# Attention product as 64x64 array tiles over two output banks

## The edit

The values are kept once per row, without zeroed parts, with each block of 64 keys on both halves of the partitions. `p_sb` holds both groups of a half side by side, so that a transpose takes 64 keys of two groups at once; the six transposes of a half go into two banks (`bank_op`), and one copy takes all 768 columns. `attend` is twelve products of 64 keys by 64 features by 128 columns, on four quarters of the array, that write the same two banks. `transpose_p` of a half waits for `split_o` of the half before. The opening has 12 filler transposes in place of 4, and the lists of calls of TensorE, ScalarE, VectorE and GpSimd are in a new order (two pieces of TensorE's are shown).

```diff
-        v = sb("v", [P, B, 3, P])
+        v = sb("v", [P, B, 2, DH])
...
-        p_sb = sb("p_sb", [P, 2, PW])
-        pt = sb("pt", [P, G, PW])
+        p_sb = sb("p_sb", [P, 2, 2, 3, 2, HALF])
+        pt = sb("pt", [P, 2, 2, PW])
...
-        bank_p = psum("bank_p")
         bank_q01 = ctx.enter_context(nc.psum_tensor("bank_q01", [P, 2, 512], F32))
         bank_q = [bank_q01[:, 0, :], bank_q01[:, 1, :]]
-        bank_o = psum("bank_o")
+        bank_op = ctx.enter_context(nc.psum_tensor("bank_op", [P, 2, 512], F32))
+        bank_o = bank_op[:, 0, :]
...
             def normalise(n, g):
 
                 pool.wait_ge(rden_ready[g], n + 1)
-                wait(pool, pt_psum[other(g)], since_other(g, n))
-                of, to, r = p_raw[:, g % 2, :], p_sb[:, g % 2, :], rden[:, HG * g:HG * (g + 1)].unsqueeze(2)
-                pool.tensor_tensor(to[:, 0:2 * P].rearrange("p (e j) -> p e j", e=2), low_blocks(of)[:, :, 2:LOW],
-                                   r[:, 0:2, :].broadcast_to([P, 2, P]), ALU.mult)
-                pool.tensor_tensor(to[:, 2 * P:PW].rearrange("p (e j) -> p e j", e=2), up_blocks(of)[:, :, 2:UP],
+                wait(pool, pt_psum[g // 2], n)
+                of, r = p_raw[:, g % 2, :], rden[:, HG * g:HG * (g + 1)].unsqueeze(2)
+                to = p_sb[:, g // 2, :, :, g % 2, :]
+                pool.tensor_tensor(to[:, :, 0:2, :], low_blocks(of)[:, :, 2:LOW].rearrange("p e (b j) -> p e b j", b=2),
+                                   r[:, 0:2, :].unsqueeze(3).broadcast_to([P, 2, 2, HALF]), ALU.mult)
+                pool.tensor_tensor(to[:, :, 2, :], up_blocks(of)[:, :, 2:UP],
                                    r[:, 2:4, :].broadcast_to([P, 2, HALF]), ALU.mult).then_inc(p_ready[g], 1)
 
...
-            def copy_p(n, g):
-
-                act.wait_ge(pt_psum[g], n + 1)
-                wait(act, pv_psum[g // 2], n)
-                act.activation(pt[:, g, :], bank_p[:, 0:PW], ACT.Copy).then_inc(pt_ready[g], 1)
+            def copy_p(n, half):
+
+                act.wait_ge(pt_psum[half], n + 1)
+                wait(act, pv_psum[half], n)
+                act.activation(pt[:, half, :, :], bank_op[:, :, 0:PW], ACT.Copy).then_inc(pt_ready[half], 1)
 
             def split_o(n, half):
 
                 act.wait_ge(pv_psum[half], n + 1)
                 wait(act, wo_half[half], n)
-                act.activation(ot_h[:, 4 * half:4 * half + 4, :], bank_o[:, :].rearrange("p (c t) -> p c t", c=4),
+                act.activation(ot_h[:, 4 * half:4 * half + 4, :].rearrange("p (g r) t -> p g (r t)", g=2), bank_op[:, :, 0:2 * P],
                                ACT.Identity, bias=null_v_col).then_inc(ot_h_ready[half], 1)
 
             def net_tanh(layer, transposed, bank):
...
                 base = null_v.unsqueeze(1).broadcast_to([P, 2, DH])
-                for half in range(2):
-                    cols = slice(half * DH, (half + 1) * DH)
-                    dve.tensor_tensor(to[:, :, half, cols], of, base, ALU.subtract)
-                for half in range(2):
-                    r = slice(half * DH, (half + 1) * DH)
-                    last = dve.tensor_tensor(to[r, :, 2, r], of[0:HALF, :, :], base[0:HALF, :, :], ALU.subtract)
+                for keys in range(2):
+                    for half in range(2):
+                        k, r = slice(keys * HALF, (keys + 1) * HALF), slice(half * HALF, (half + 1) * HALF)
+                        last = dve.tensor_tensor(to[r, :, keys, :], of[k, :, :], base[k, :, :], ALU.subtract)
                 last.then_inc(v_ready_of_pair, 1)
...
-                dve.scalar_tensor_tensor(out=ot_l[:, cs, :], in0=bank_o[:, :].rearrange("p (c t) -> p c t", c=4),
-                                         scalar=null_v_col, in1=ot_h[:, cs, :].bitcast(F32),
+                hi, lo = (t[:, cs, :].rearrange("p (g r) t -> p g (r t)", g=2) for t in (ot_h, ot_l))
+                dve.scalar_tensor_tensor(out=lo, in0=bank_op[:, :, 0:2 * P], scalar=null_v_col, in1=hi.bitcast(F32),
                                          op0=ALU.add, op1=ALU.subtract).then_inc(ot_ready[half], 1)
...
-                    pe.transpose(bank_p[:, 0:P], ident[:, :], ident[:, :])
+                    pe.transpose(bank_op[:, 1, 0:P], ident[:, :], ident[:, :])
...
-            def transpose_p(n, g):
-
-                pe.wait_ge(p_ready[g], n + 1)
-                wait(pe, pt_ready[(g + 3) % G], n if g == 0 else n + 1)
-                for k in range(PW // P):
-                    cols = slice(k * P, (k + 1) * P)
-                    last = pe.transpose(bank_p[:, cols], p_sb[:, g % 2, cols], ident[:, :])
-                last.then_inc(pt_psum[g], 1)
-
-            def attend(n, half):
-
-                pe.wait_ge(pt_ready[2 * half + 1], n + 1)
-                pe.wait_ge(pt_ready[2 * half], n + 1)
-                pe.wait_ge(v_ready_of_pair, pair_of(n) + 1)
+            def transpose_p(n, half):
+
+                pe.wait_ge(p_ready[2 * half + 1], n + 1)
+                pe.wait_ge(p_ready[2 * half], n + 1)
                 wait(pe, ot_ready[1 - half], n + half)
                 if n == 0 and half == 0:
                     pe.wait_ge(net_step, SILU1)
-                gs = slice(2 * half, 2 * half + 2)
-                o = bank_o[:, :].rearrange("p (g r u i) -> p g r u i", g=2, r=2, u=2)
-
-                up = pt[:, gs, 2 * P:PW].rearrange("p g (r i) -> p g r i", r=2)
-                pe.matmul(o[:, :, :, 0, :], v[:, row_of(n), 2, :], up, start=True, stop=True)
                 for e in range(2):
-                    r, cols = slice(e * DH, (e + 1) * DH), slice(e * P, (e + 1) * P)
-                    p = pt[:, gs, cols].rearrange("p g (r i) -> p g r i", r=2)
-                    last = pe.matmul(o[r, :, :, 1, :], v[:, row_of(n), e, r], p, start=True, stop=True)
+                    for b in range(3):
+                        last = pe.transpose(bank_op[:, e, b * P:(b + 1) * P],
+                                            p_sb[:, half, e, b, :, :].rearrange("p g j -> p (g j)"), ident[:, :])
+                last.then_inc(pt_psum[half], 1)
+
+            def attend(n, half):
+
+                pe.wait_ge(pt_ready[half], n + 1)
+                pe.wait_ge(v_ready_of_pair, pair_of(n) + 1)
+                for b, (keys, u) in enumerate(((0, 1), (1, 1), (0, 0))):
+                    for g in range(2):
+                        k = slice(g * HALF, (g + 1) * HALF)
+                        for e in range(2):
+                            o = bank_op[e * DH:(e + 1) * DH, g, 0:2 * P].rearrange("p (r u i) -> p r u i", r=2, u=2)
+                            p = pt[k, half, e, b * P:(b + 1) * P].rearrange("p (r i) -> p r i", r=2)
+                            last = pe.matmul(o[:, :, u, :], v[k, row_of(n), keys, :], p, start=(b != 1), stop=(b != 0))
                 last.then_inc(pv_psum[half], 1)
...
             transpose_x(1)
             net_positions()
-            idle(4)
+            idle(12)
             project_first_keys_values()
             project_first_queries()
             project_queries(0, 0, 1)
             project_queries(0, 1, 0)
             project_queries(0, 1, 1)
             project_queries(0, 2, 0)
-            transpose_keys_values(0)
+            net_transposes(CEN1, bank_o)
             scores(0, 0)
-            net_transposes(CEN1, bank_o)
...
-            transpose_p(5, 2)
+            transpose_p(5, 1)
             scores(6, 1)
-            transpose_p(5, 3)
+            attend(5, 1)
             output(5, 0)
             output(5, 1)
-            attend(5, 1)
+            output(5, 2)
+            transpose_p(6, 0)
             scores(7, 0)
-            transpose_p(6, 0)
-            output(5, 2)
+            attend(6, 0)
             output(5, 3)
-            transpose_p(6, 1)
             output(5, 4)
             output(5, 5)
-            transpose_p(6, 2)
-            attend(6, 0)
             output(5, 6)
-            transpose_p(6, 3)
             output(5, 7)
+            transpose_p(6, 1)
             scores(7, 1)
...
```

More of the change, by code:

```diff
@@ L377, in build @@
         p_ready = sems("p_ready", G)
-        pt_psum = sems("pt_psum", G)
-        pt_ready = sems("pt_ready", G)
+        pt_psum = sems("pt_psum", 2)
+        pt_ready = sems("pt_ready", 2)
         pv_psum = sems("pv_psum", 2)
@@ L627, in _ @@
             causal_bias0(0)
+            net_deviation(MV1, VE1)
             masked_bias(0, 0)
-            net_deviation(MV1, VE1)
             causal_bias0(1)
-            null_norm()
             masked_bias(0, 1)
             masked_bias(0, 2)
+            masked_bias(0, 3)
+            x_deviation(2)
+            x_deviation(3)
             normalise(0, 0)
-            x_deviation(2)
             normalise(0, 1)
-            x_deviation(3)
-            masked_bias(0, 3)
-            normalise(0, 2)
             masked_bias(1, 0)
@@ L642, in _ @@
             net_deviation(MV2, VE2)
-            normalise(0, 3)
+            normalise(0, 2)
             masked_bias(1, 2)
```

(331 more changed lines are left out.)

53 lines of the change are left out of this document (13 added, 40 removed).

## What the kernel has to compute

```python
x = x + _L0(x, bias, mask, ...)      # x: 32 x 128 x 512
x = x + _L1(x, ...)
# each layer: 16 heads of 64, one key head shared by all heads, one null key and value
xn = layernorm(x, g_in)
q = (xn @ Wq).reshape(b, n, H, DH).transpose(0, 2, 1, 3)
k, v = split(xn @ Wkv)               # 64 wide each; a null key and value in front
sim = jnp.einsum('bhid,bjd->bhij', q, k)   # layer 1: q and k normalised and scaled
sim = jnp.where(causal or masked, neg, sim + bias)   # layer 1: bias from a small network of positions
attn = jax.nn.softmax(sim, axis=-1)
out = jnp.einsum('bhij,bjd->bhid', attn, v)
out = out.transpose(0, 2, 1, 3).reshape(b, n, H * DH)
return layernorm(out @ Wo, g_out)
```

## Baseline

| what | value |
| --- | --- |
| time, median of 3 runs | 176.62 us (175.38 to 177.21) |
| time of the profiled execution | 175.93 us, span 174.0 us |
| spans of the 8 cores | 172.3 to 174.0 us |
| PE busy | 164.5 us (95%), 1470 products |
| weight loads busy | 134.6 us (77%) |
| DVE, ACT, POOL busy | 126.7, 117.1, 104.7 us |
| chain that ended last | PE 83%, DVE 6%, ACT 3%, issue 2% |
| granted TensorE clock of the cores | 0.976 to 0.999 |

### Profiler output for the unedited kernel

One profiled execution on the slowest core, in us unless ns is written; L12 is line 12 of the kernel. 1 busy time (PEld: TensorE's weight loads), 2 busy tenths in 40 slices (PEclk: granted clock), 3 DMA queues, 4 the chain that ended last, 5 costly groups with the idle time before them and its releaser, 6 DMA issues.

```text
span 174.0 us, 4565 instructions; the slowest of 8 cores (172.3 to 174.0 us)
## 1 busy us (share of the span) xinstructions
PE 164.5 (95%) x1470; PEld 134.6 (77%) x1470; DVE 126.7 (73%) x461; ACT 117.1 (67%) x406; POOL 104.7 (60%) x189
## 2 busy tenths in 40 slices
PE   6799998999999999999999998999999999999980
PEld 6589996679979778676997895999866667676880
DVE  0688867978337689897792795569878997793473
ACT  3173666888799896855974176398999766968200
POOL 1537975667661985771335032895999989984011
PEclk9957999999999999999999999999999999999998
DMA  6799991000699936810000006000000000010111
GB/s 142 207 304 344 332 321 46 6 0 0 202 229 363 144 56 138 216 70 4 0 2 0 0 4 226 23 0 0 4 0 2 4 2 0 4 60 0 64 60 62
DMA packets 8139, 15.83 MB, mean 91 GB/s; under 512 B 1970, under 2 KB 4658, under 8 KB 7476
## 3 DMA queue, kind: packets, MB, share of 16 engines
q1 hardware_dynamic: 7824, 15.45, 30.6%
q10 hardware_dynamic: 292, 0.09, 0.2%
HBM read 13.70 MB, written 1.84 MB: 89 GB/s over the span
## 4 chain that ended last, share of the span: by engine, by line
PE 83%; DVE 6%; ACT 3%; issue 2%; DMA 2%; POOL 2%; DVEq 0%; ACTq 0%; POOLq 0%
PE bank_q L1531 22%; PE bank_y L1747 22%; PE bank_s L1702 6%; PE bank_p L1712 6%; PE bank_o L1731 5%; PE bank_o L1727 4%; PE bank_q L1760 3%; PE bank_t L1531 3%; PE bank_y L1531 3%; DMA x_all<-in_x 2%; PE bank_t L1581 2%; ACT p_raw L843 2%; PE bank_q L1536 1%; DVE x_moments_sb L1147 1%; DVE y_t L1321 1%
## 5 line engine op out<-in xcount | busy, mean ns | idle before, releaser
L843 ACT ACTIVATE p_raw<-s_sb,neg_m 128x66 f32<-128x66 f32 (+1 forms) x128 | 46.5, 372 | 4.0 <-DVE neg_m L1260 3.6
L1531 PE MATMUL bank_q<-xt_h,wq_h 128*128 128x256 f32 x124 | 36.0, 290 | 0.2 <-issue 0.2
L1531 PE MATMUL bank_q<-xt_h,wq_l 128*128 128x256 f32 x124 | 35.0, 282 | 0.0
L1531 PE MATMUL bank_q<-xt_l,wq_h 128*128 128x256 f32 x124 | 34.9, 281 | 0.0
L569 POOL TENSOR_TENSOR p_sb<-p_raw,rden 128x256 f32<-128x256 f32 x32 | 20.8, 649 | 19.8 <-DVE rden L1267 19.3
L560 POOL TENSOR_TENSOR bias_g<-bias,mask_row 128x260 f32<-128x260 f32 x32 | 22.4, 700 | 4.7 <-DVE neg_m L1251 3.4
L843 ACT ACTIVATION_READ_ACCUMULATOR p_raw<-s_sb,neg_m 128x1 f32 x128 | 24.9, 195 | 0.0
L1747 PE MATMUL bank_y<-wo_h,ot_h 128*128 128x512 f32 x56 | 24.3, 435 | 0.3 <-DVE y_t L1321 0.3
L1531 PEld LDWEIGHTS bank_q<-xt_h,wq_h 128*128 128x128 f32 x124 | 23.4, 189 | 0.4 <-issue 0.4
L1531 PEld LDWEIGHTS bank_q<-xt_l,wq_h 128*128 128x128 f32 x124 | 23.5, 189 | 0.0
L1531 PEld LDWEIGHTS bank_q<-xt_h,wq_l 128*128 128x128 f32 x124 | 23.3, 188 | 0.0
(11 more groups left out here) (155 smaller groups left out, 376.3 us busy)
## 6 DMA issues: line engine op xcount, KB each, us to landing
raw<-in_wq SPq DMA_DIRECT2D x8, 512.0 KB, 10.7
wo_raw<-in_wo SPq DMA_DIRECT2D x4, 1024.0 KB, 6.8
x_all<-in_x SPq DMA_DIRECT2D x4, 256.0 KB, 9.7
w_sb<-in_w SPq DMA_DIRECT2D x1, 1024.0 KB, 14.0
bias<-in_bias SPq DMA_DIRECT2D x2, 392.0 KB, 10.4
bias_table<-net SPq DMA_DIRECT2D x1, 768.0 KB, 11.0
out_x<-x_all SPq DMA_DIRECT2D x3, 256.0 KB, 2.0
raw<-in_wkv SPq DMA_DIRECT2D x2, 256.0 KB, 6.4
```

What stands on the lines that cost most here:

```text
L843: last = act.activation(p_raw[:, g % 2, lo:hi], s_sb[:, g % 2, lo:hi], ACT.Exp, bias=neg_m[:, h:h + 1], scale=-1.0 if layer_of(n) == 0 els ...
L1531: last = pe.matmul(to, a, b, start=(k == 0), stop=(k == len(passes) - 1))
```

## Forecast, written ahead of the run

TensorE was taken to bound the kernel where the change acts: 176.6 - 6.1 (products) + 1 (fillers) + 2 (PE waits) = 173.5 us. It predicted 173.4 us, range 169.5 to 178.5.

## Measured

Slower: a run takes 3.0% more time than it did.

The changed kernel takes 1.030 times the time of the kernel before (95% interval 1.020 to 1.040): two runs of 181.23 and 182.17 us against a median of 176.51 us. In its other two runs (189.05 and 191.32 us) one die had a lower clock, and the ratio leaves them out. The forecast was 173.4 us with a range up to 178.5 us.

The account below looks back on a forecast made before the run.

Parts of the forecast that it names:

- Bottleneck: From 133.5 to 163.8 us TensorE was taken as the bound, busy 30.04 of 30.30 us.
- longer dependence: Each half runs transposes, one copy, product, two splits before the next transposes; PE waits put at 2 us in all.
- The product's gain: Attention products: 24 passes at 26 ns take 0.63 us, not 1.01; 0.38 us less per half, 6.1 us over sixteen.
- The transposes were said to keep their time: Transposes of the attention halves: still 96 in number, with unchanged time, so no gain or loss.
- The copy: ScalarE's copy of 768 elements: about 0.9 us against 488 ns for 384; 16 copies save ScalarE about 1 to 2 us.
- The eight more filler transposes of the opening: Opening: eight more fillers cost 2.1 us, half estimated to come back through a higher clock; net cost 1 us.
- The strongest way to the slower side: Both layers: shared banks make PE wait about 0.6 us per half, 9.6 us, ending near 181 us; slower by over 1%: 0.22.

## Review

### Why the prediction was wrong

The forecast was 173.4 us (its own sum gives 173.5), and the changed kernel took 181.2 to 182.2 us.

- **Bottleneck.** It was said that TensorE bounds the kernel where the change acts. That held in the late part of layer 1, where TensorE is busy for 26.29 of 26.53 us in the changed kernel too, and it is why one wait on TensorE's path moved the time.
- **The step that failed: where PE (TensorE) would wait.** The forecast put 2 us on all waits of PE for the longer dependence (transposes, one copy, product, two splits), and nothing on the rebuilt lists of the other engines. That longer dependence costs almost nothing: with one conversion of weights put back in its old place, PE waits 0.4 us in all for the copies and 0.2 us for the splits. The loss sits in ScalarE's list. The first conversion of layer 1's output weights had been moved from behind the split of item 3's first half to in front of the copy for item 2's second half. Its load lands 2.7 to 7.8 us later than ScalarE gets there; the engine takes its calls in order, so the copy behind it is late, and PE stood idle 1.0 to 6.1 us on the eight cores. This is the main cause of the measured outcome: with this one call put back the kernel takes 175.4 us instead of 181.2 to 182.2 us (ratio to the kernel before 0.999 against 1.030), and this one call moved alone in the kernel before takes it from 176.2 to 183.5 us (1.042). The Trainium skill, "PSUM — Partial Sum Buffer", section "Engine vs sequencer instructions", says that the queues of ScalarE, VectorE and GpSimd are "strict FIFO". The trace agrees: the copy's input was ready at 74.9 us on the slowest core, and it started at 80.04 us, right behind the conversion.
- **The clock behind the wait was not in the sum.** On the slowest core the granted clock was 0.50 for some 6 us after 4.7 us of idle time, and the same twelve output products took 2.45 us longer than on a core that had waited 1.0 us. The Trainium skill, "TensorE: Matmul & The Clock Gate", section "HAM oscillation — how this bites in real kernels", tells of groups of products that start at the lower clock after a wait for a DMA; the trace agrees, at one wait in place of many.
- **The product's gain: right mechanism, half the size.** The 24 passes of an attention product were priced at 0.63 us by the pace of the scores (32 passes in 0.84 us), against 1.01 us before, 6.1 us over sixteen halves. That pace was taken per pass, but half of the scores' passes have 66 columns and half 130, while those of the product all have 128, as two rows of the kernel before and one of the changed kernel show:

```profile
L1702 PE MATMUL bank_s<-kt,qt 64*64 64x130 f32 x192 | 9.5, 284 | 0.6 <-ACT qt L787 0.6
L1702 PE MATMUL bank_s<-kt,qt 64*64 64x66 f32 x192 | 7.2, 218 | 0.0
...
L1709 PE MATMUL bank_op<-pt,v 64*64 64x128 f32 x384 | 14.8, 286 | 5.3 <-ACT pt L851 5.1
```

Taken per column, the same row gives 0.84 x 3072 / 3136 = 0.82 us for the product, and that is what it takes behind output products. With the conversion put back, on a core that lost nothing in the opening, the chain has 0.81 to 0.82 us for those. Of the products that follow scores, two take 0.66 us and four 0.86 to 0.89 us; each of those four starts right behind the end of its copy. So the mean gain in the chain is about 0.19 us, 3.0 us over sixteen.

- **The transposes were said to keep their time.** They gained. Six in one call take 0.66 us most often, where two calls of three took 0.33 and 0.48 us: some 0.15 us in most halves, by estimate 2 us over sixteen.
- **The copy** was estimated at 0.9 us and took 0.81 us.
- **The eight more filler transposes of the opening** were put at 1 us net, and eight fewer gave 1.5 us (175.4 to 173.9 us, both with the conversion put back).
- **The strongest way to the slower side** was named as a wait of 0.6 us in each half through the shared banks. The direction was right and the cause was not: there was one wait, on one load.

What the change is worth without that wait shows on a core that loses nothing in the opening. With the conversion put back such cores take 168.6 to 169.5 us, and in the kernel before they take 172.0 to 172.5 us: some 3.2 us, near the forecast of 3.1. That nearness is luck: the product's gain is half of what was forecast, and the transposes, put at nothing, give most of the rest. The slowest core decides, and here the new lists are more fragile. In the changed kernel with the conversion put back, a core that was 4.1 us late after the opening ended 3.9 us late; in the kernel before, core 7 reached its first full projection at 15.62 us and core 0 at 12.42 us, 3.2 us apart, and they ended 1.6 us apart (174.0 and 172.4 us). In nine of ten runs of this repaired kernel the slowest core ended 4.0 to 5.5 us behind the fastest, and in 13 runs of the kernel before 0.4 to 3.6 us. So with 12 fillers next to nothing of the gain is left (175.4 against 176.2 us). Why the order before absorbs half of such a delay and the new one none was not tried.

### What to carry to other kernels

When an engine's list is rebuilt, look at each call that waits for a DMA, and ask what stands behind it: a conversion of weights that nobody needs for 10 us must not stand in front of a copy that TensorE needs next. Compare the time at which the load lands on the latest core with the time at which the list reaches it. The rows of the kernel before already allowed this. On its slowest core the load was issued at 69.02 us and took about 6.5 us, so it landed at about 75.5 us, while the copy in front of which the conversion was put started at 71.76 us:

```profile
69.02 1.29 SPq L417 DMA_DIRECT2D wo_raw<-in_wo  x1
...
71.76 0.48 ACT L851 ACTIVATE pt<-bank_p 128x384 f32<-128x384 f32 x1
```

Before a pace is carried from one group of products to another, look at the columns of a pass, and not only at the number of passes. Price a wait of TensorE with the lower clock behind it, and read all cores: here a spread between them went with such a wait.

### What was not expected of the hardware

- A product on quarters of the array can cost about 0.16 us less behind scores, which use the array in the same quarters, than behind output products, which use all of it (0.66 against 0.82 us for 24 passes). The scores too take 0.68 us behind such a product in one place of the chain, and 0.83 to 0.84 us elsewhere. That the common form is the cause was not tested, and the four products that started right behind their copy did not have this gain. Two such rows of the chain, from core 4 of the kernel with the conversion put back (start us, us, what), the first behind scores, the second behind output products:

```profile
72.26 0.66 PE bank_op L1709 x24
...
79.81 0.81 PE bank_op L1709 x24
```

- The lower clock followed waits much shorter than 4.7 us, and not at one fixed delay. On core 4 of the changed kernel PE waited 3.2 us, yet the product behind the wait took 0.89 us, as at the upper clock, and the clock was 1.00 until 80 us and 0.55 in the 2 us after, behind that product. On cores 0 and 7, which waited 1.0 and 1.3 us, it stayed at 1.00. On core 3 PE waited 1.9 us, and the clock between 74 and 76 us was 0.51:

```profile
73.80 1.39 PE L1709 MATMUL bank_op<-pt,v 64*64 64x128 f32 x24 [1.90 <-ACT pt L851]
```
